# A bf16 scratch copy of w2T for the repeated column loads, and a split wait on w1

## The diff under test

After each of the eight first loads of a column block, ScalarE's DMA queue stores the cast `w2t` slot to a bf16 scratch tensor `w2b`. The six pairs that need a column block again (3, 4, 7, 8, 11, 12) load it from `w2b` through SyncE's queue, which stands ahead of the mask loads of the same pair. The wait for w1 is split: half of the contraction is awaited before a row block's first matmul, the other half before its 17th.

```diff
+    w2b = nc.dram_tensor("w2b", [D, D], BF16)
...
-                        ).then_inc(w1_ld, 16)
+                        ).then_inc(w1_lda if h < 2 else w1_ldb, 16)
...
-                        if qq >= 2:
-                            g.wait_ge(p1_pe, K_BEFORE[qq - 1])
+                        if TC_FIRST[qq]:
+                            if qq >= 2:
+                                g.wait_ge(p1_pe, K_BEFORE[qq - 1])
+                                if TC_FIRST[qq - 2]:
+                                    g.wait_ge(wb_st[P_PAIRS[qq - 2][1]], 16)
...
                 def _(sync):
                     for qq, (sb, tc) in enumerate(P_PAIRS):
+                        if not TC_FIRST[qq]:
+                            sync.wait_ge(p1_pe, K_BEFORE[qq - 1])
+                            if TC_FIRST[qq - 2]:
+                                sync.wait_ge(wb_st[P_PAIRS[qq - 2][1]], 16)
+                            sync.wait_ge(wb_st[tc], 16)
+                            sl2 = (qq % 2) * NC * 512
+                            sync.dma_start(
+                                out=w2t[:, sl2:sl2 + NC * 512]
+                                    .rearrange("p (c t) -> p c t", t=512),
+                                in_=w2b.rearrange("(c p) t -> p c t", p=128)
+                                    [:, :, tc * 512:(tc + 1) * 512],
+                            ).then_inc(wr_ld[qq % 2], 16)
                         for k in PAIR_TILES[qq]:
...
                 def _(s):
+                    acts = []
+                    for qq, (sb, tc) in enumerate(P_PAIRS):
+                        if TC_FIRST[qq]:
+                            acts.append((K_BEFORE[qq], 0, qq))
                     for r in range(32):
...
+                        acts.append((r + 8, 1, r))
+                    for _, kind, idx in sorted(acts):
+                        if kind == 0:
+                            qq = idx
+                            tc = P_PAIRS[qq][1]
+                            sl2 = (qq % 2) * NC * 512
+                            s.wait_ge(wt_ld[qq % 2], WT_CNT[qq])
+                            s.dma_start(
+                                out=w2b.rearrange("(c p) t -> p c t", p=128)
+                                    [:, :, tc * 512:(tc + 1) * 512],
+                                in_=w2t[:, sl2:sl2 + NC * 512]
+                                    .rearrange("p (c t) -> p c t", t=512),
+                            ).then_inc(wb_st[tc], 16)
...
-                            t.wait_ge(w1_ld, 64 * (sb + 1))
-                        t.wait_ge(wt_ld[qq % 2], 16 * (qq // 2 + 1))
+                            t.wait_ge(w1_lda, 32 * (sb + 1))
+                        if TC_FIRST[qq]:
+                            t.wait_ge(wt_ld[qq % 2], WT_CNT[qq])
+                        else:
+                            t.wait_ge(wr_ld[qq % 2], WT_CNT[qq])
...
                             for dc in range(NC):
+                                if new_sb and k == PAIR_TILES[qq][0] and dc == 16:
+                                    t.wait_ge(w1_ldb, 32 * (sb + 1))
```

More of the change, by code:

```diff
@@ L93 @@
     WT_DONE.append(_tot[qq % 2])
+WT_CNT = []
+_fc = {}
+for _qq in range(NP):
+    _key = (TC_FIRST[_qq], _qq % 2)
+    _fc[_key] = _fc.get(_key, 0) + 16
+    WT_CNT.append(_fc[_key])
 ATT_SC = [[S for S in range(32) if KEEP[S][oc]] for oc in range(8)]
@@ L144, in build_nc @@
     q_st = semn("q_st", 2)
-    w1_ld = sem1("w1_ld")
+    w1_lda = sem1("w1_lda")
+    w1_ldb = sem1("w1_ldb")
+    wb_st = semn("wb_st", 8)
     wt_ld = semn("wt_ld", 2)
+    wr_ld = semn("wr_ld", 2)
     mk_ld = semn("mk_ld", 2)
@@ L217, in _ @@
                                                 sb * 1024:(sb + 1) * 1024],
-                                    ).then_inc(w1_ld, 16)
-                        if qq >= 2:
-                            g.wait_ge(p1_pe, K_BEFORE[qq - 1])
[L221 to L227, removed]
+                                    ).then_inc(w1_lda if h < 2 else w1_ldb, 16)
+                        if TC_FIRST[qq]:
[4 more added lines that the diff above has]
+                            sl2 = (qq % 2) * NC * 512
+                            g.dma_start(
+                                out=w2t[:, sl2:sl2 + NC * 512]
+                                    .rearrange("p (c t) -> p c t", t=512),
+                                in_=w2T.rearrange("(c p) t -> p c t", p=128)
+                                    [:, :, tc * 512:(tc + 1) * 512],
+                            ).then_inc(wt_ld[qq % 2], 16)
                         for k in PAIR_TILES[qq]:
@@ L299, in _ @@
                 def _(s):
+                    acts = []
+                    for qq, (sb, tc) in enumerate(P_PAIRS):
+                        if TC_FIRST[qq]:
+                            acts.append((K_BEFORE[qq], 0, qq))
                     for r in range(32):
[L301 to L306, removed]
+                        acts.append((r + 8, 1, r))
[3 more added lines that the diff above has]
+                            tc = P_PAIRS[qq][1]
+                            sl2 = (qq % 2) * NC * 512
+                            s.wait_ge(wt_ld[qq % 2], WT_CNT[qq])
+                            s.dma_start(
+                                out=w2b.rearrange("(c p) t -> p c t", p=128)
+                                    [:, :, tc * 512:(tc + 1) * 512],
+                                in_=w2t[:, sl2:sl2 + NC * 512]
+                                    .rearrange("p (c t) -> p c t", t=512),
+                            ).then_inc(wb_st[tc], 16)
+                        else:
+                            r = idx
+                            s.wait_ge(wqev, 32 * (r + 1))
+                            s.dma_start(out=wdqT.rearrange("(c p) o -> p c o", p=128)
+                                        [:, :, r * 128:(r + 1) * 128],
+                                        in_=asm2[:, (r % 2) * D:(r % 2) * D + D]
+                                        .rearrange("p (c o) -> p c o", o=128)
+                                        ).then_inc(q_st[r % 2], 16)
                 @block.tensor
@@ L322, in _ @@
                     for qq, (sb, tc) in enumerate(P_PAIRS):
-                        if sb not in seen_sb:
+                        new_sb = sb not in seen_sb
+                        if new_sb:
                             seen_sb.add(sb)
-                            t.wait_ge(w1_ld, 64 * (sb + 1))
-                        t.wait_ge(wt_ld[qq % 2], 16 * (qq // 2 + 1))
+                            t.wait_ge(w1_lda, 32 * (sb + 1))
+                        if TC_FIRST[qq]:
+                            t.wait_ge(wt_ld[qq % 2], WT_CNT[qq])
+                        else:
+                            t.wait_ge(wr_ld[qq % 2], WT_CNT[qq])
                         for k in PAIR_TILES[qq]:
@@ L359, in _ @@
                     sync.wait_ge(p1_ev, NK)
+                    for _tc in range(8):
+                        sync.wait_ge(wb_st[_tc], 16)
                     sync.wait_ge(p1_st[0], 16 * ((NK + 1) // 2))
@@ L412, in _ @@
                 def _(s):
+                    for _tc in range(8):
+                        s.wait_ge(wb_st[_tc], 16)
                     for u in range(2):
@@ L505, in _ @@
                 def _(v):
+                    for _tc in range(8):
+                        v.wait_ge(wb_st[_tc], 16)
                     for u in range(2):
```

## The program it belongs to

```python
def _L0_attn_ref(x, w1, w2, b2, sparse_mask):
    attn = jnp.einsum('ds,td->st', w1, w2) * sparse_mask      # 4096 x 4096
    y = jnp.einsum('bds,st->bdt', x, attn) + b2
    return jax.nn.gelu(y, approximate=False)
def _L0_ffn_ref(x, qweight, scales, scaled_zeros, bias):
    w = (qweight.astype(jnp.float32) * scales + scaled_zeros).reshape(O, I)
    return jnp.einsum('bsi,oi->bso', x, w) + bias
x = x + 0.5 * _L0_ffn_ref(_layernorm(x), qweight, scales, scaled_zeros, bias)
x = x + _L0_attn_ref(_layernorm(x), w1, w2, b2, sparse_mask)
x = x + 0.5 * _L0_ffn_ref(_layernorm(x), qweight, scales, scaled_zeros, bias)
```

## The kernel as it stood

| | us |
|---|---|
| time, median of 2 runs | 3250.32 (3158.37 to 3342.26) |
| profiled execution, its own time | 3200.29 |
| its span, slowest core (core 4) | 3198.6 |
| spans of the eight cores | 3126.3 to 3198.6 |
| first stage (to about) | 1490 |
| TensorE matmul busy | 1883.5 (59%) |
| VectorE busy | 752.3 (24%) |

### Its profile

How to read it: one execution, slowest core, us unless ns; L and a number is a source line. 1 busy time by engine, 2 the same in 40 slices (tenths; PEclk the granted TensorE clock), 3 DMA queues, 4 the chain that set the end, 5 groups by cost and what they waited for, 6 DMA issues and landing times.

```text
span 3198.6 us, 25281 instructions; the slowest of 8 cores (3126.3 to 3198.6 us)
## 1 busy us (share of the span) xinstructions
PE 1883.5 (59%) x8136; PEld 849.8 (27%) x8280; DVE 752.3 (24%) x3395; ACT 168.3 (5%) x157; POOL 90.5 (3%) x126
## 2 busy tenths in 40 slices
PE   0563036371038272154689956799718897658996
PEld 0231013130014130022333322333303343223332
DVE  0052135381038250000400042400022003241000
ACT  0000000000000000000300022100030001130000
POOL 1000000000000000000000000000000000000000
PEclk9875567685568575577689957799858897668887
DMA  9577977897978867845243213233281430142432
GB/s 154 96 124 114 159 120 123 129 157 110 157 115 135 116 115 116 125 88 155 88 155 109 64 36 117 65 126 105 86 282 53 135 128 22 48 127 70 140 105 105
DMA packets 369805, 365.93 MB, mean 114 GB/s; under 512 B 135568, under 2 KB 338096, under 8 KB 363536
## 3 DMA queue, kind: packets, MB, share of 16 engines
q0 software_dynamic: 81952, 134.14, 28.5%
q1 hardware_dynamic: 156144, 196.62, 19.2%
q10 hardware_dynamic: 131584, 33.56, 6.1%
HBM read 432.64 MB, written 57.54 MB: 153 GB/s over the span
## 4 chain that ended last, share of the span: by engine, by line
PE 54%; DMA 16%; DVE 11%; another core or an unknown queue 9%; issue 7%; ACT 2%; DVEq 1%; POOL 0%; SPq 0%; ACTq 0%; POOLq 0%
PE ps L486 35%; PE pa L332 14%; DMA w2t<-w2T 13%; DVE asm L290 3%; DVE x_sb L566 3%; DVE hT L552 2%; PE ptr L317 2%; DVE h_tmp L541 2%; DMA x_sb<-x_in 2%; PE tr L466 2%; PE ps L496 1%; DVE wout L265 1%; DMA y_out<-x_sb 1%; ACT sq_scr L430 1%
## 5 line engine op out<-in xcount | busy, mean ns | idle before, releaser
L486 PE MATMUL ps<-mv,hT 128*128 128x512 bf16 x4438 | 1106.3, 413 | 151.5 <-DVE x_sb L566 137.4
L332 PE MATMUL pa<-w2t,w1blk 128*128 128x512 bf16 x1714 | 443.8, 424 | 835.7 <-DMA w2t<-w2T 828.6
L486 PEld LDWEIGHTS ps<-mv,hT 128*128 128x128 bf16 x4536 | 471.0, 105 | 784.9 <-issue 366.4
L332 PEld LDWEIGHTS pa<-w2t,w1blk 128*128 128x128 bf16 x1760 | 186.1, 107 | 1082.6 <-issue 938.8
L566 DVE SCALAR_TENSOR_TENSOR x_sb<-ps,x_sb 128x512 f32<-128x512 f32 x128 | 80.8, 687 | 1024.6 <-PE ps L496 1024.6
L466 PE MATMUL tr<-ident_bf,h_tmp 128*128 128x128 bf16 x768 | 129.6, 264 | 257.7 <-DVE h_tmp L541 243.6
L277 DVE TENSOR_TENSOR aev<-pa,mkt 128x512 bf16<-128x512 f32 x55 | 38.0, 691 | 965.0 <-PE pa L332 965.0
L265 DVE TENSOR_SCALAR wout<-qt,scl_sb,zro_sb 128x128 bf16<-128x128 bf16 x1024 | 231.1, 306 | 0.3 <-issue 0.3
L317 PE MATMUL ptr<-ident_bf,wout 128*128 128x128 bf16 x1024 | 162.2, 232 | 46.0 <-DVE asm L290 36.3
L290 DVE COPY asm<-ptr 128x128 bf16<-128x128 bf16 x1024 | 167.1, 218 | 18.0 <-PE ptr L317 3.6
L466 PEld LDWEIGHTS tr<-ident_bf,h_tmp 128*128 128x128 bf16 x768 | 80.1, 104 | 309.1 <-issue 291.7
(11 more groups left out here) (31 smaller groups left out, 141.1 us busy)
## 6 DMA issues: line engine op xcount, KB each, us to landing
mv<-wdqT SPq DMA_DIRECT2D x32, 4096.0 KB, 13.9
w2t<-w2T POOLq DMA_DIRECT2D x14, 4096.0 KB, 38.0
w1blk<-w POOLq DMA_DIRECT2D x16, 2048.0 KB, 38.1
qt<-qw POOLq DMA_DIRECT2D x32, 1024.0 KB, 11.3
wdqT<-asm ACTq DMA_DIRECT2D x32, 1024.0 KB, 9.6
x_sb<-x_in SPq DMA_DIRECT2D x8, 2048.0 KB, 19.1
y_out<-x_sb SPq DMA_DIRECT2D x8, 2048.0 KB, 14.3
mkt<-mask SPq DMA_DIRECT2D x55, 256.0 KB, 3.7
```

What stands on the lines that cost most here:

```text
L332: ins = t.matmul(pa[k % 2][:], w1blk[:, dc * 1024 + st * 128: dc * 1024 + st * 128 + 128], w2t[:, (qq % 2) * NC * 512 + dc * 512: (qq % 2) ...
L486: t.matmul(psb[j][:], hT[:, ic * 512 + j * 128: ic * 512 + j * 128 + 128], mv[:, sl + ii * 512:sl + ii * 512 + 512], start=(ii == 0), stop ...
```

## Measured

New time over old: 0.9696, so faster.

| | before | after |
|---|---|---|
| time, median | 3173.1 us (10 runs) | 3166.27 us (11 runs) |
| ratio after/before | | 0.9696, 95% interval 0.9661 to 0.9731 |
| profiled execution, own time | 3200.29 us | 3076.26 us |
| spans of the eight cores | 3126.3 to 3198.6 us | 3025.2 to 3074.5 us |
| last matmul of the first stage starts, median of cores | 1472.4 us | 1357.2 us |

The change is faster by 3.0%: 3173.1 x 0.9696 = 3077 us, 96 us less. The first stage is shorter by 115 us between the two traces, the second stage is the same within 3.4 us.

A forecast was written before the change was run, and what follows sets the result against it. The first stage was taken as bound by the arrival of w2T columns, for which TensorE waits 828.6 us unhidden. 106 + 51 - 42 - 5 = 110 us less than some 3170 gave 3060 us, range 2985 to 3140.

The forecast's parts named there:

- The waits of the second pairs vanish, 106 us: First stage, pairs 4, 8 and 12: bf16 loads issued early remove TensorE's waits of 37.96, 36.78 and 31.27 us, minus 106.
- Each boundary gives 27 us for w2t and about 4 us for the split: First pairs of row blocks 1 to 3: these savings, less the next pair's prefetch, net minus 17 us each, minus 51.
- A reload beside another load costs 13.9 us: First stage: prefetch lengthens each boundary by 13.9 us; loads of pairs 2, 6, 10 take up to 14 each, plus 42.
- The stores cost 5 us: First stage: write-back stores of the bf16 copy lie mostly under matmuls and the dequantization, plus 5 us.
- The second stage does not change: Second stage, after about 1490 us: stays at 1709 us at a clock of 0.78.
- The way to no change: all 14 new transfers push a load back, 195 us against 157 us: Eight stores and six reloads each delay a software load 13.9 us, eating the 157 us gain: about 3210 us; same 0.16.

## Afterwards

### Why the prediction was right in direction and size, and which terms were off

The prediction was 3060 us, 110 us less, with a range of 2985 to 3140; the ratio of 0.9696 makes it 3077 us, 96 us less. A pair is one row block with one column block of w2T; a boundary is TensorE's wait between two row blocks, ahead of the first pair of the new one. Waits are those of TensorE, summed over three pairs of a kind. The main cause of the gain is where the w2T transfers of the six repeated column blocks lie: before, each was issued only once TensorE had nothing left to do, and TensorE stood still for it in full. With the whole change TensorE no longer waits at the second pair of a row block (125.8 us before, 0 after), and waits 43.0 us less at the three row block boundaries; 55.8 us come back at the pairs ahead of the boundaries.

- **The waits of the second pairs vanish, 106 us.** Right, and too small: 125.8 us vanished. The failing step was to take the transfer's time from the chain (37.96, 36.78 and 31.27 us) for TensorE's wait. The wait was longer, 46.1, 47.6 and 32.1 us as medians of the cores. At the first two the load's issue stood in GpSimd's queue behind the load of the next FFN strip, and that waited for VectorE to dequantize a strip, 7.23 us in the chain:

```profile
454.81 7.23 DVE wout L265 x32
...
462.57 0.53 POOL qt L202
...
463.45 37.96 DMA w2t<-w2T
```

  At the third no strip is left, and the wait is that of the transfer (32.1 and 31.27 us). For this part the early order is enough: with the f32 loads of these three pairs issued at the row block's start and no bf16 copy at all, the kernel was at 0.9802 (0.9756 to 0.9849) of the kernel before, and the waits at 34.4 us; with the bf16 reloads of these pairs alone, on the same chip, it was at 0.9831 (0.9781 to 0.9881).
- **Each boundary gives 27 us for w2t and about 4 us for the split.** 31 us each was right or somewhat too small: with only the first pairs reloaded the boundaries fell from 279.4 to 183.3 us, 32 each. That kernel ran on another chip, on which waits that nothing had changed were 6% longer; with that taken out I estimate 38. The split was undersized: the 16 matmuls between the two halves take 5.7 to 5.9 us, where I had counted 4, so 17.5 us in three boundaries and not 12. That is a figure of the waits; no time shows it.
- **A reload beside another load costs 13.9 us.** Right in mechanism, too small in size. 13.9 us was the landing time of a 4 MB transfer in the second stage, where the DMA engines are busy 0.33 of the time. Beside a casting load it costs more: the boundaries are 53 us longer with the second pairs' reloads than without (236.4 against 183.3, 17.7 us each across two chips, an estimate of 22 with their difference taken out; 20.6 and 16.5 us where w2t loads from f32 as well). The pairs ahead of a boundary are 55.8 us longer (18.6 us each), and 54.8 us on a second chip; on a third it was only 41.2 us, 13.7 each (192.9 us with the reloads against 151.7 with the stores alone). The forecast had 42 and 42 us. The queue's own share says the same as the larger figures. DMA queues of the changed kernel (packets, MB, share of 16 engines) while pair 10's w2t loads, 1131 to 1179 us, first the casting queue, then the one with the reload:

```profile
q0 software_dynamic: 4160, 4.33, 59.5%
q1 hardware_dynamic: 4256, 4.46, 37.8%
```

and at the boundary, 1197 to 1270 us:

```profile
q0 software_dynamic: 4208, 8.52, 70.4%
q1 hardware_dynamic: 4256, 4.46, 25.1%
```

  37.8% of 48 us is 18.1 us and 25.1% of 73 us is 18.3 us of all 16 engines, close to the 18 us that the waits of this kernel grew by. TensorE is idle there, but for the 16 matmuls, and the engines are full (0.97 and 0.96 of the time), so that what one queue takes of them the other's load lands later by. The Trainium skill says on its page "Trainium Kernel Development and Optimization", under Key Constraints, that DMAs from the SyncE, ScalarE and GpSimd queues share the same 16 engines and interleave; by that a second queue gives no second path, and these shares agree.
- **The stores cost 5 us.** Right: the kernel that makes the eight stores and reads none of them back was at 1.002 (0.9979 to 1.006) of the kernel before, an interval of 7 us less to 20 us more.
- **The second stage does not change.** Right: 1688.9 us before and 1685.5 us after from the last matmul of the first stage.
- **The way to no change: all 14 new transfers push a load back, 195 us against 157 us.** The eight stores push nothing back that can be measured. The six reloads do, by 18 us each, 53 + 56 = 109 us, against a gross gain of 126 + 96 = 222 us at the second pairs and the boundaries.

The balance is 222 - 109 = 113 us by the waits and 96 us by the ratio. The forecast had 106 + 93 = 199 us gross and 42 + 42 us for the reloads: 23 us too little gain and 25 us too little cost. That they nearly cancel, and the sum came out so close, is luck. The net of 43 us at the boundaries is measured between the two kernels themselves; its parts, 96 and 53 us, lean on a kernel of another chip (113 and 66 us if scaled). The waits come from one profiled execution of each kernel, and that of the kernel before, 3200.29 us, was some 30 us longer than the quicker ones without the profile (3158.37 to 3174.90 us), so the traces overstate the gain: the difference between the spans' medians is 117 us. How much of the 17 us between 113 and 96 that is, is open.

The size is that of one chip. On another the change without the split was about 5.4% faster than the kernel before (3075 against 3250 us). There the kernel before was 80 us slower than on the first chip and the changed one was not. No run shows why.

Whether the early issue or the cheaper transfer is the larger share of the second pairs' part is not settled. Early f32 loads took their waits from 125.8 to 34.4 us and added 17 us at the boundaries, 74 us net, but TensorE also waited 38 us longer for VectorE (74.2 against 36.3 us), which leaves 36 us; the time fell by 64 us. Late bf16 reloads, with the first pairs' reloads in place in both kernels, took the waits from 131.1 to 89.9 us and left the boundaries alone (183.3 and 182.1 us), 41 us; the time fell from 0.9880 (0.9819 to 0.9940) to 0.9776 (0.9692 to 0.9860), intervals that overlap. Either alone does a good part. Once the transfer is bf16, issuing it early was worth 36 us of waits (89.9 us at the pairs against 54.3 at the boundaries), an estimate of 27 with the chips' difference taken out; in time, 0.9776 against 0.9696 on another chip, this stays uncertain.

### What to carry to other kernels

Where an engine stands still while the DMA engines are full, a transfer moved ahead of its use is not free: it costs what its queue takes of the 16 engines in that stretch, to be read from the queue's share there and not from its landing time in a quiet one. A load that waits in program order behind stores in its own queue is worth finding first, because issuing it earlier is a reordering and needs no copy: here that alone gave 2.0% (0.9802). And a repeated casting load is worth storing once, if the stores fall under compute: here eight stores of 4 MB cost nothing measurable, and each reload took 18 us of the engines where the casting load took 32. A gain read on one chip is not yet the gain on the next: here it was 3.0% on one and some 5.4% on another.

### What the runs showed of the hardware that I had not expected

- The same 4 MB bf16 load landed in 14.6 us nearly alone (303 GB/s), in 44.3 us beside two casting loads and one strip store, and in 60.8 us as the median of the reloads in the changed kernel.
- The casting load of w2T moves 4 MB into the core at 135 GB/s with the engines at 0.97 of the time. The stretch of pair 10's load before, and its queues (packets, MB, share):

```profile
1186.00:1220.00 34.00, 0.00 (x0) 0.00 (x0) 0.00 (x0) 0.00 (x0) 1.73 (x2) 0.51 0.97 135
```

```profile
q0 software_dynamic: 4158, 4.32, 94.1%
```

  94.1% of 34 us is 32.0 us for these 4 MB, against 18.1 us for a reload beside a casting load and 89.8% of 16 us = 14.4 us for a reload nearly alone. The Trainium skill's page "DMA: Bandwidth & Descriptors", section "SWDGE vs HWDGE vs iDMA", states that a cast during a DMA is possible only from GpSimd's queue; no run here shows that, but it says why the repeated loads can change queues only after a copy in bf16 exists.
- An early load can stall a stage through a third party: with early f32 loads VectorE waited 37.2 us for strip stores, which landed in 22.2 us as a median instead of 9.6; before it did not wait for them.
- Chips differ: the kernel before took 3173.1, 3222.18 and 3259.72 us as medians on three chips, 49 and 38 us apart where the change is worth 96. A ratio against the same chip does not remove this: the changed kernel took 3056 to 3085 us on the first chip, and without the split 3072.34 and 3077.79 us on the third, where the kernel before was slowest.
